# Layer 2 by half rows: first halves of two rows before their second halves, and the next product ahead of each maximum

### What is the reference?

```python
# x: (6144, 128), adj: (6144, 6144), mostly zeros
h = jnp.maximum(_layernorm(x, axis=-1), 0.0)
x = x + _L0_gnn_ref(h, adj, ...)       # layer 1: adj @ x_norm, gates, layer norm
h = jnp.maximum(_layernorm(x, axis=-1), 0.0)
x = x + _L1_gnn_ref(h, adj, ...)       # layer 2: attention, where the change acts

def _L1_gnn_ref(X, A, W, b, a_s, a_r):
    H = X @ W.T + b
    s = H @ a_s
    r = H @ a_r
    e = jax.nn.leaky_relu(A * s + A * r.T, negative_slope=0.2)
    masked = jnp.where(A > 0, e, NEG)
    att = jax.nn.softmax(masked, axis=1)
    return att @ H
```

### What was edited?

The halves of a pair are now numbered 0 to 3 as first half of tile 0, first half of tile 1, second half of tile 0, second half of tile 1. Scores, masks, ReLUs and exponentials follow that order. On VectorE the product of the next half comes between the leaky part and the maximum of this one; the maximum of a second half begins from that of the first half, so a row maximum is one small instruction where it was two. On ScalarE a step is one half: mask of the next half, copy of a block, exponential of the half three back, copies of two more blocks, the ReLU between or ahead of them. On TensorE the banks of the next half are opened ahead of the turned block where they were opened behind it, and the counts of exponentials for which blocks 0 and 6 of a pair wait follow the new order.

```diff
+            def half_at(i, h):
+                h, i = h % HALVES, i + h // HALVES
+                return i, 2 * (h // 4) + h % 2, h % 4 // 2
...
-            def step(i, s, start=False, fresh=False, last=False, here=True):
-                for c in range(2):
-                    base = (2 * (s % 2) + c) * VU // 4
-                    if not (start and s == 2 and c == 0):
-                        exps(i, s - 1, c, start or fresh)
-                    if not (start and s == 2 and base == 0):
-                        evacuate1(i, s - 2, base - 1, start and s == 2)
-                    ahead = (i, s + c, 1 - c) if (here if c == 0 else not last) else None
-                    if ahead and not (start and s == 2 and c == 0):
-                        masks(*ahead)
-                    evacuate1(i, s - 2, base, start and s == 2)
-                    if ahead:
-                        relus(*ahead)
-                    evacuate1(i, s - 2, base + 1, start and s == 2)
+            def step(i, h, first=False, fresh=False, masked=False, ahead=True):
+                q = 2 * i + h // 4 - 1
+                v = 3 * (h % 4)
+                if ahead and not masked:
+                    masks(i, h + 1)
+                if not (first and v == 0):
+                    evacuate1(q, v - 1, first)
+                exps(i, h - 3, fresh)
+                if v == 0:
+                    if ahead:
+                        relus(i, h + 1)
+                    evacuate1(q, 0, first)
+                else:
+                    evacuate1(q, v, first)
+                    if ahead:
+                        relus(i, h + 1)
+                evacuate1(q, v + 1, first)
...
             def turn1(q, qs, v, first):
                 c = v // (VU // 2)
                 if v % (VU // 2) == 0:
-                    pe.wait_ge(exp_done, 2 * (c + 1) if first else 2 * (2 * q + 1) + c + 1)
+                    pe.wait_ge(exp_done, 4 * q + 2 * (c + 1))
...
             def pair(q, qs, first, last=False):
                 for v in range(VU):
+                    n = 4 * q + 5 + v // 3
+                    more = not last or n < 2 * NT
+                    if v % 3 == 0 and more:
+                        open_leaky(n)
                     turn1(q, qs, v, first)
                     if v == 0 and not first:
                         gather1(q - 1, 1 - qs, VU - 1)
                     if v >= 1:
                         gather1(q, qs, v - 1)
-                    n = 4 * q + 5 + v // 3
-                    if not last or n < 2 * NT:
-                        if v % 3 == 0:
-                            open_leaky(n)
-                        if v % 3 == 1:
-                            add_r(n, (v // 3 + 1) % 2)
+                    if v % 3 == 1 and more:
+                        add_r(n, (v // 3 + 1) % 4 // 2)
...
+            def score_max(i, h):
...
+                if c:
+                    vec.wait_ge(half_max, n - 1)
                 met(vec)
+                vec.tensor_tensor_reduce(half, half, mask[h % 4][:], 1.0, maxes[:, s, 0:1] if c else LOWEST, ALU.subtract,
+                                         ALU.max, maxes[:, s, c:c + 1]).then_inc(half_max, 1)
...
+            def row_max(i, h):
...
+                vec.wait_ge(half_max, n + 1)
+                vec.tensor_scalar(negmax[:, s:s + 1], maxes[:, s, c:c + 1], -1.0 / UNIT, None, ALU.mult).then_inc(max_ready, 1)
...
-            def step(i, s, first):
-                q = 2 * i + s // 2 - 2
-                if s % 2 == 0 and not first:
-                    finish(q, s // 2)
-                score(i, s, 0)
-                score(i, s, 1)
-                row_max(i, s)
+            def step(i, h, first=False, ahead=True):
+                score_leaky(i, h)
+                if ahead:
+                    score_product(i, h + 1)
+                score_max(i, h)
+                if h % 4 == 0 and not first:
+                    finish(2 * i + h // 4 - 2, h // 4)
+                if h % 4 >= 2:
+                    row_max(i, h)
```

More of the change, by code:

```diff
@@ L320, in start_of @@
             return e * (NG - SUPER) * UG // (NG - 1)
[L322 to L329, removed]
+        HALVES = 2 * SLOTS1
+        def half_at(i, h):
+            h, i = h % HALVES, i + h // HALVES
+            return i, 2 * (h // 4) + h % 2, h % 4 // 2
         block = ctx.enter_context(nc.Block())
@@ L527, in seed_next, with masks @@
                     load_carry(g + 1)
-            def masks(i, s, c):
-                i, s = at_slot(i, s)
-                n = nth(i, s, c)
+            def masks(i, h):
+                n = HALVES * i + h
+                i, s, c = half_at(i, h)
                 act.wait_ge(half_full[s][c], 16 * len(LOADS[c]) * (i + 1))
@@ L535, in masks @@
                     act.wait_ge(half_max, n - 3)
-                buf = n % 4 if isinstance(n, int) else (2 * s + c) % 4
-                act.activation(mask[buf][:], slot[s][:, c * HALF:(c + 1) * HALF], ACT.Relu,
+                act.activation(mask[h % 4][:], slot[s][:, c * HALF:(c + 1) * HALF], ACT.Relu,
                                scale=STEEP, bias=ones[:]).then_inc(mask_ready, 1)
@@ L542, in epilogue @@
                 if g == NG - 2:
-                    masks(0, 0, 1)
-                    masks(0, 1, 1)
+                    masks(0, 2)
+                    masks(0, 3)
                 ln_seed(epi_act, epi_vec, g, "out", estat)
@@ L569, in _, with relus @@
                 if NG - 4 <= g < NG - 2:
-                    masks(0, g - (NG - 4), 0)
+                    masks(0, g - (NG - 4))
             copy_acc(NG - 1)
-            def relus(i, s, c):
-                i, s = at_slot(i, s)
-                n = nth(i, s, c)
+            def relus(i, h):
+                n = HALVES * i + h
+                i, s, c = half_at(i, h)
                 act.wait_ge(leaky_opened, n - EH + 1)
@@ L581, in relus, with exps @@
                                bias=s08_col[:, bass.ds(SLOTS1 * i + s, 1)]).then_inc(relu_ready, 1)
-            def exps(i, s, c, first):
-                i, s = at_slot(i, s)
+            def exps(i, h, fresh=False):
+                q = 2 * i + h // 4
+                i, s, c = half_at(i, h)
                 act.wait_ge(max_ready, SLOTS1 * i + s + 1)
-                if c == 0 and not first:
-                    act.wait_ge(fin_vec.sem, fin_vec.at(2 * i + s // 2 - 2, "total"))
+                if h % 4 == 0 and not fresh:
+                    act.wait_ge(fin_vec.sem, fin_vec.at(q - 2, "total"))
                 half = slot[s][:, c * HALF:(c + 1) * HALF]
@@ L591, in exps, with evacuate1 @@
                                accum_out=sums[:, s, c:c + 1]).then_inc(exp_done, 1)
-            def evacuate1(i, s, v, first):
-                i, s = at_slot(i, s)
-                n = (2 * i + s // 2) * VU + v
+            def evacuate1(q, v, first=False):
+                n = q * VU + v
                 act.wait_ge(probs_turned, n + 1)
@@ L615, in scale_out @@
                 mm.then_inc(fin_scaled, 1)
-            def step(i, s, start=False, fresh=False, last=False, here=True):
-                for c in range(2):
-                    base = (2 * (s % 2) + c) * VU // 4
-                    if not (start and s == 2 and c == 0):
-                        exps(i, s - 1, c, start or fresh)
-                    if not (start and s == 2 and base == 0):
-                        evacuate1(i, s - 2, base - 1, start and s == 2)
-                    ahead = (i, s + c, 1 - c) if (here if c == 0 else not last) else None
-                    if ahead and not (start and s == 2 and c == 0):
-                        masks(*ahead)
-                    evacuate1(i, s - 2, base, start and s == 2)
-                    if ahead:
-                        relus(*ahead)
-                    evacuate1(i, s - 2, base + 1, start and s == 2)
[L633 to L638, removed]
+            def step(i, h, first=False, fresh=False, masked=False, ahead=True):
[7 more added lines that the diff above has]
+                if v == 0:
+                    if ahead:
+                        relus(i, h + 1)
[5 more added lines that the diff above has]
+                evacuate1(q, v + 1, first)
+                if v == 0 and not first:
+                    copy_sums(q - 1, h // 4 % 2)
+                if h % 4 == 1 and not first:
+                    scale_out(q - 1, h // 4 % 2)
             last = NG - 1
             epi_exp(last)
-            masks(0, 2, 0)
+            masks(0, EH)
             ln_seed(epi_act, epi_vec, last, "out", estat)
-            relus(0, 2, 0)
-            masks(0, 2, 1)
+            relus(0, EH)
+            masks(0, EH + 1)
             seed_next(last)
@@ L649, in _ @@
             epi_r(last)
[L650 to L655, removed]
-            with act.Fori(1, NI - 1) as i:
[L657 to L662, removed]
+            exps(0, 0, True)
+            for h in range(EH, HALVES + 3):
+                step(0, h, first=h < HALVES, fresh=True, masked=h == EH)
```

(50 more changed lines are left out.)

### What did one profiled run look like?

How to read it: one execution, slowest core, us unless ns; L and a number is a source line. 1 busy time by engine, 2 the same in 40 slices (tenths; PEclk the granted TensorE clock), 3 DMA queues, 4 the chain that set the end, 5 groups by cost and what they waited for, 6 DMA issues and landing times.

```text
span 1581.1 us, 19906 instructions
## 1 busy us (share of the span) xinstructions
PE 1467.9 (93%) x6685; PEld 1049.8 (66%) x6685; DVE 1230.7 (78%) x1875; ACT 1024.3 (65%) x1009; POOL 24.2 (2%) x35
## 2 busy tenths in 40 slices
PE   5999999999999995799999999999999999999998
PEld 3555544444444442688888888888888887888887
DVE  5666454544544769999999999999999999999990
ACT  3333100000000222899999999999999999999994
POOL 0000000000000000000000000000000000000000
PEclk9999999999999997799999999999999999999999
DMA  7999888888899976244444444444444454444410
GB/s 251 303 305 299 304 307 314 304 312 309 309 349 387 343 266 226 80 164 167 166 166 166 167 166 166 167 168 167 172 170 173 170 173 169 173 170 170 168 35 11
DMA packets 113611, 338.07 MB, mean 214 GB/s; under 512 B 8864, under 2 KB 58016, under 8 KB 95136
## 3 DMA queue, kind: packets, MB, share of 16 engines
q1 hardware_dynamic: 81888, 312.36, 56.5%
q10 hardware_dynamic: 31680, 25.17, 4.8%
HBM read 321.77 MB, written 15.73 MB: 213 GB/s over the span
## 4 chain that ended last, share of the span: by engine, by line
PE 33%; ACT 27%; DVE 19%; issue 19%; DMA 2%; ACTq 1%; DVEq 0%; POOLq 0%; POOL 0%; SPq 0%
PE psum L716 19%; ACT mask L537 10%; ACT probT L600 8%; PE psum L827 7%; ACT psum L580 3%; DVE early L1196 3%; ACT early L590 3%; PE psum L818 2%; DVE early L1205 2%; DMA scratch<-in_x_dram 2%; ACT stage L590 1%; DVE moments L872 1%; DVE early L1184 1%; DVE scratch L1060 1%; ACT scratch L475 1%
## 5 line engine op out<-in xcount | busy, mean ns | idle before, releaser
L827 PE MATMUL psum<-probT,feats 128*128 128x256 f32 x2304 | 559.6, 386 | 56.2 <-ACT probT L600 56.2
L716 PE MATMUL psum<-ring_mem,gated 128*128 128x512 f32 x1152 | 509.0, 594 | 1.0 <-DVE gated L1007 1.0
L827 PEld LDWEIGHTS psum<-probT,feats 128*128 128x128 f32 x2304 | 414.7, 190 | 129.2 <-ACT probT L600 82.9
L716 PEld LDWEIGHTS psum<-ring_mem,gated 128*128 128x128 f32 x1152 | 216.8, 191 | 247.9 <-issue 244.6
L600 ACT ACTIVATE probT<-psum 128x1024 f32<-128x1024 f32 x288 | 302.4, 1050 | 16.3 <-PE psum L818 16.3
L1205 DVE CUSTOM_DVE_ANT_0 stage<-stage,mask 128x3072 f32<-128x3072 f32 x48 | 161.2, 3359 | 9.1 <-DVE stage L1196 9.1
L818 PE MATMUL psum<-ident,early 128*128 128x128 f32 x1152 | 151.1, 275 | 7.7 <-ACT early L590 7.7
L1205 DVE CUSTOM_DVE_ANT_0 early<-early,mask 128x3072 f32<-128x3072 f32 x44 | 147.8, 3359 | 8.2 <-DVE early L1196 8.2
L818 PEld LDWEIGHTS psum<-ident,early 128*128 128x128 f32 x1152 | 134.7, 141 | 25.7 <-issue 10.3
L818 PE MATMUL psum<-ident,stage 128*128 128x128 f32 x1152 | 149.5, 273 | 0.1
L818 PEld LDWEIGHTS psum<-ident,stage 128*128 128x128 f32 x1152 | 133.1, 140 | 17.8 <-issue 2.1
(11 more groups left out here) (115 smaller groups left out, 1114.0 us busy)
## 6 DMA issues: line engine op xcount, KB each, us to landing
ring_mem<-in_adj_cols_dram SPq DMA_DIRECT2D x144, 1024.0 KB, 5.9
early<-in_adj_dram SPq DMA_DIRECT2D x72, 768.0 KB, 5.6
stage<-in_adj_dram SPq DMA_DIRECT2D x72, 768.0 KB, 5.5
early<-in_adj_dram SPq DMA_DIRECT2D x72, 256.0 KB, 3.1
stage<-in_adj_dram SPq DMA_DIRECT2D x72, 256.0 KB, 3.1
scratch<-carry ACTq DMA_DIRECT2D x12, 768.0 KB, 7.9
carry<-scratch ACTq DMA_DIRECT2D x12, 512.0 KB, 9.5
scratch<-in_x_dram SPq DMA_DIRECT2D x12, 256.0 KB, 9.2
```

Of the source, the lines that this page charges most:

```text
L716: mm = pe.matmul(acc0[g % 3], gated[:, c * CB + j, :], slot0[:, j, :], start=c == 0 and j == 0, stop=c == NC - 1 and j == CB - 1)
L827: mm = pe.matmul(acc1[qs], feats[:, blk, :], probT[v % 2][:, j * 2 * P:(j + 1) * 2 * P], start=blk == 0, stop=blk == NT - 1)
```

### How long did it take before?

| | before |
|---|---|
| time, median of 3 (lowest to highest), us | 1589.97 (1588.4 to 1591.24) |
| time of the profiled execution, us | 1582.95 |
| its span in the profile, us | 1581.1 |
| busy: PE / PEld / DVE / ACT, us | 1467.9 / 1049.8 / 1230.7 / 1024.3 |
| copies of turned blocks on ACT (L600), 288 | 302.4 us, 1050 ns each |
| exponentials of half rows on ACT (L590), 96 | 277.9 us, 2894 and 2896 ns each |
| masks of half rows on ACT (L537), 96 | 276.1 us, 2876 ns each |
| masked maxima on DVE (L1205), 92 of 3072 columns | 309.0 us, 3359 ns each |

### What happened to the run time?

Slower: a run takes 12.4% more time than it did.

| | before | after |
|---|---|---|
| time, median (lowest to highest), us | 1589.18 (1586.91 to 1591.24) | 1786.34 (1786.08 to 1787.40) |
| ratio to before, 95% interval | 1 | 1.1242 [1.1223, 1.1262] |
| profiled execution / its span, us | 1582.95 / 1581.1 | 1786.08 / 1784.2 |
| granted TensorE clock, mean over the span | 0.988 | 0.905 |
| a pair in the steady stretch, us | 39.04 | 47.46 |

The kernel is 12.4% slower, 197 us. A pair is taken from L1225, once per pair. The prediction counted 22 intervals, the last of which spans a place where the program's order differs between the two kernels. Here 21 intervals are used for every kernel: 680.9 to 1500.8 us before, 702.9 to 1699.5 us after.

What follows compares the result with a forecast made beforehand. ScalarE was taken to set the pace: 37.9 us of own work plus 4.0 us of stalls, 2.9 us more a pair, 64 us over 22 pairs, about 3 us in the last, a little off: 1650 us, range 1620 to 1668.

Steps and rivals of the forecast that it cites:

- 22 intervals: Steady stretch, 680.9 to 1539.7 us of the kernel before: 22 pairs of 39.04 us each, by which the loss was multiplied.
- ScalarE sets the pace, and VectorE's savings don't show: Steady pairs: ScalarE's own work is 37.9 us a pair; VectorE loses a wait and small reductions but doesn't end last.
- The waits of masks for loads go away: ScalarE's masks ask for loads later; the 16.0 us load wait should go, with it at best all 1.1 us a pair.
- Two places a pair, where block 0 and block 6 wait for the exponential just issued, then an older gather, then the next turn: TensorE turns only after ScalarE's exponential, does an older gather, turns the next block; each place stalls ScalarE 2.0 us.
- The stall of 2.0 us a place, 4.0 us a pair, less 1.1 us of waits: 2.9 us more a pair: ScalarE in steady pairs: 37.9 + 4.0 = 41.9 us a pair, 2.9 us more, times 22 is 64 us.
- a chain of 6.8 us at the end of the kernel before: Exponential at 1539.65 to copy of block 1 at 1546.46; 4.8 us of ScalarE work there leaves 2.0 us stall a place.
- The sum: Whole kernel: 2.9 us more a pair times 22 is 64 us, plus about 3 us in the last pair.
- A little off because some of the stall may be filled: Allowance on the whole time: some of ScalarE's stall may be filled, so the forecast was taken down a little to 1650 us.

### Why the direction was right and the size was wrong

**The main cause.** The forecast was 1650 us, range 1620 to 1668; the kernel took 1786.3 us for 1589.2 us. The change puts the exponential on ScalarE right ahead of two turned blocks of each pair, so that TensorE stands idle 3.0 and 3.4 us twice a pair and then, in 41 of 43 such places, does the late work at half its clock while ScalarE waits for it. A pair went from 39.04 to 47.46 us, 8.42 us more. The profiled spans differ by 203.1 us: 10.3 us lie ahead of the first copy of a turned block (658.2 us for 647.9 us) and 193 behind it, which is 23 times 8.42. Two parts were priced by keeping TensorE busy with 20 unused transposes in each gap, which left the order as it was and held the granted clock at 1.00: the kernel then took 1667.4 us, a pair 42.11 us. So the halved clock costs 5.35 us a pair, or 1786.3 - 1667.4 = 119 us in all, and the order costs 3.07 us a pair, or 1667.4 - 1589.2 = 78 us in all.

**ScalarE sets the pace, and VectorE's savings don't show.** Right as to VectorE: with its old order of maximum and product put back in the changed kernel the time was 1785.9 us for 1786.3 us. ScalarE's busy time stayed at 38 to 39 us a pair, but its waits for turned blocks grew to 8.9 us a pair (149.6 us from 700 to 1500 us), so ScalarE and TensorE set the pace in turn.

**The waits of masks for loads go away.** Right. They were 16.0 us between 700 and 1560 us and are 0.0 after.

**Two places a pair, where block 0 and block 6 wait for the exponential just issued, then an older gather, then the next turn.** Right as to the places and the chain. Both show up as TensorE's waits of 3.0 and 3.4 us for the exponential. A rearrangement of TensorE alone, with the older gather ahead of the turned block, brought 1609.0 us.

**The stall of 2.0 us a place, 4.0 us a pair, less 1.1 us of waits: 2.9 us more a pair.** About right for the order alone, wrong as the whole price. With the clock held up ScalarE waits 3.5 us a pair for turned blocks (66.5 us from 700 to 1500 us), the order costs 3.07 us a pair, and the chain from the exponential to the second copy takes 6.76 us; the forecast had 6.81 us.

**The step that failed: the durations on that chain.** The prediction put the stall at 2.0 us a place, from a chain of 6.8 us at the end of the kernel before. There TensorE has the same dependence, but an older gather runs until the exponential ends, so that TensorE hardly stands still, and the granted clock is 1.00 from 1540 to 1550 us:

```profile
1540.71 1.89 PE L827 MATMUL psum<-probT,feats 128*128 128x256 f32 x8
...
1542.65 1.09 PE L818 MATMUL psum<-ident,stage 128*128 128x128 f32 x8
...
1543.58 1.97 PE L827 MATMUL psum<-probT,feats 128*128 128x256 f32 x8
...
1545.39 1.04 PE L818 MATMUL psum<-ident,stage 128*128 128x128 f32 x8
```

What TensorE's idle time would do to TensorE itself was put at nothing, without a reason. In the changed kernel the chain takes 9.74 us at block 0 (exponential at 1215.25, second copy at 1224.99) and 9.46 us at block 6 (1239.66 and 1249.12), 2.9 and 2.7 us above 6.8 us, because eight transposes took 1.96 us for 1.03 us and the gather 3.62 us for 1.89 us. These two add up to 5.6 us a pair, and the filled gaps gave back 5.35 us. The sum had 1657 us and the forecast 1650 us; the missing term is 119 us. "A little off because some of the stall may be filled" was also the wrong way: the kernel with full clock took 1667.4 us, about 10 us above the sum, which counts nothing ahead of the first copy of a turned block, where 14 us arose (662.1 us for 647.9 us).

The profile of the kernel before held part of the warning. Between the two layers TensorE stood idle several times, for 6.2 to 11.4 us; from 620 to 640 us it was busy 6.13 of 20 us and was granted 0.50. The first turned block behind that took 1.94 us for its eight transposes:

```profile
620.00:640.00 20.00, 6.13 (x16) 3.68 (x16) 17.02 (x54) 6.71 (x9) 0.00 (x0) 0.50 0.05 14
```

```profile
645.30 1.94 PE L818 MATMUL psum<-ident,early 128*128 128x128 f32 x8 [7.75 <-ACT early L590]
```

These rows show the price of a low clock, but not that 3 us of idle time are enough to bring it down.

The Trainium skill, page "TensorE: Matmul & The Clock Gate", section "What's actually happening", states that half rate is the default state and that activity releases it; the trace agrees, with 0.50 granted in the 5.7 us behind the idle time and 0.97 in the 18 us of work after them. The same page, section "HAM oscillation — how this bites in real kernels", tells of a matmul loop whose wait in every iteration lets the clock fall each time, so that the transition is paid over and over. By that rule the price belongs to every pair; the trace agrees in 41 of 43 idle places.

**What stayed open.** Why one gap lowers the clock and another of the same length doesn't. With the gap ahead of block 6 filled and the one ahead of block 0 left, 2.9 us long each time, the clock fell at 15 of 21 places and stayed at 1.00 at 6. What combination of idle and busy time brings it down is not shown. Nor were the last 10 us taken apart by which even the best rearrangement (1597.5 us) stays above the kernel before; in its trace the first copy of a turned block comes 6.3 us late (654.2 us for 647.9 us), so a part of them lies ahead of the steady stretch.

**A wrong idea on the way.** I expected that putting the exponential ahead of the copy and the mask would bring the time back to 1560 to 1595 us. It took 1718.8 us, because exponential, copy, mask of the next half, product that needs this mask, maximum and next exponential then form a ring of 12.7 us (two exponentials in a row start at 1218.41 and 1231.09 in its trace). With the maximum moved ahead of the product as well, the ring was open: 1597.5 us. So VectorE's new order costs 121 us when ScalarE's exponential comes first in its step, and nothing in the changed kernel, where it comes late. What it costs with the exponential late and TensorE's stall gone was not measured by itself; with the older gather moved the kernel that has both took 1609.0 us.

### What carries over to other kernels?

When a change makes TensorE wait in every iteration, price the wait with TensorE's work behind it at both clocks; here the slower clock cost more (119 us) than the order itself (78 us). Look in the steady stretch for what lies on ScalarE between the producer of a tile and the copy that needs its turned form, and give TensorE older work to do in the wait: the gather moved ahead of the turn took back 177 of 197 us. When a chain's time is taken from another part of a trace, check that the engines on it were as idle there as they will be in the new place. Before moving one instruction earlier, follow what releases it around all engines, since its own consumers may turn out to feed it.

### What did the runs show of the hardware?

- Twenty unused transposes of 128x128 in a 3 us gap, 2.35 us of work, held the granted clock at 1.00 and made the kernel 119 us faster.
- In the changed kernel the granted clock stayed at 0.50 for 5.7 us of nearly full work of TensorE behind the gap (5.66 us busy), in which eight transposes took 1.96 us for 1.03 us and eight matmuls of 256 columns 3.62 us for 1.89 us.
- Equal gaps didn't have equal effects. Of gaps of 2.9 us that came once a pair, with the other gap of the pair filled, 15 of 21 were followed by a fall of the clock, and 7 of them by slow transposes (over 1.4 us for eight). Of gaps of 2.9 to 3.5 us that came twice a pair, 41 of 43 were followed by slow transposes.
- Short gaps can do it too: with the exponential at the head of ScalarE's step, gaps of 0.5 to 1.1 us stood ahead of block 0, and 9 of 21 were followed by slow transposes, with other gaps of TensorE not far ahead.
